# Gathering values and denominators into full rows, and carrying the key mask in the keys' stacks, in a three-attention block

### Which function is being tuned?

```python
mod = cond_global @ adaLN_W + adaLN_b                     # nine rows per sample: shift, scale, gate for three parts
x_norm = _ln(x, norm1_w) * (1 + sc_msa) + sh_msa          # layer 0, self-attention with rope and a 128 x 128 mask
x = x + g_msa * (_attn(q, k, v, attn_mask) @ attn_out_W)
xc = _ln(x, normc_w) * (1 + sc_x) + sh_x                  # layer 0, cross-attention on the 77 context tokens
qc, kc, vc = xc @ cq_W, cond_tokens @ ck_W, cond_tokens @ cv_W
x = x + g_x * (_attn(qc, kc, vc, cond_kv_mask) @ co_W)    # a mask of 77 keys for each sample
x = x + g_mlp * mlp(_ln(x, norm2_w) * (1 + sc_mlp) + sh_mlp)
# layer 1: x + (attention(ada_ln(x), ada_ln(ctx)) @ Wp + bp), cross-attention without a mask

def _attn(q, k, v, mask):
    s = einsum('bqhd,bkhd->bhqk', q, k) / sqrt(HD)
    a = softmax(where(mask, s, finfo.min), axis=-1)
    return einsum('bhqk,bkhd->bqhd', a, v)
```

### What does the change do?

Four things are altered.

1. The columns of `vz` are laid out differently for p = 1 (denominators first), so that in the bank the values of p = 1 stand in the rows in which p = 0 has its denominators. VectorE's `read_out` then picks with a column of ones and zeros (`lower`): two multiplications and two multiply-adds on 128 x 128 give `vv`, all values in 128 full rows, and `dd`, all denominators. A shuffle of `dd` (each row r takes row r xor 8) gives `den`. All are 128 x 128.
2. The output projection is one matmul for a group in stages 1 and 2 and one for a sample in stage 3, with a dense weight `wo`, loaded in 48 pieces where there were 24. "o" and "o2" are put in the same slot in stages 1 and 2.
3. The key mask of stage 2 lies in the keys' stack: row 3 of each head in a free slot, against a one in the queries' stack. Two small DMAs for a group (`bring_keys`) put it into `parts`, and `bring_stack` of the keys waits for them. The maxima's DMA now moves 128 rows into 16 partitions, zeros behind the three maxima, and so clears the one before the transposed scores. The mask matmuls of L499 go. After stage 2 GpSimd resets the row once (`empty_keys`).
4. The MLP's gated values get buffers of their own.

```diff
@@ setup: weights of the output projection
-                rows = ins[name].rearrange("(p g a e) n -> g a e p n", p=2, g=4, a=2)
+                rows = ins[name].rearrange("(p g a e) n -> g a p e n", p=2, g=4, a=2)
                 for g in range(4):
                     for a in range(2):
-                        load(c.wo[32 * g + 16 * a:32 * g + 16 * a + HD, n, :, :], rows[g, a])
+                        at = 32 * g + 16 * a
+                        for p in range(2):
+                            load(c.wo[at + HD * p:at + HD * p + HD, n, :], rows[g, a, p])
@@ setup: VectorE and PE
-            v.memset(c.wo[:], 0.0).then_inc(cleared, 1)
+            v.tensor_copy(c.parts[:, 0, 7, :], c.fourth[:, 0:1].broadcast_to([128, NT]))
+            v.tensor_copy(c.parts[:, 1, 7, :], c.first_three[:, 0:1].broadcast_to([128, NT]))
...
+            for b in range(G):
+                m = t.matmul(c.ps_nat[0][:, SC * b:SC * b + SC], c.spread[0:B, b, :], c.key_rows[0:B, :],
+                             start=b == 0, stop=b == G - 1, skip_group_check=True)
+            v.tensor_copy(c.key_sets[:], c.ps_nat[0][:, 0:NC])
@@ Plan
-            first, second = (LEAD + 17, LEAD + 19) if i < NG - 2 else (LEAD + 16, LEAD + 17)
...
+            if i < 2 * NG:
+                self.add(self.late, b + LEAD + (17 if i < NG - 2 else 16), ("o", i))
+                self.add(self.late, b + LEAD + (17 if i < NG - 2 else 16), ("o2", i))
@@ out_part
-                    for p in parts:
-                        m = t.matmul(bank[:], wo[:, p, :], c.ot[:, i % 2, p, :], start=p == 0, stop=p == 1)
+                    m = t.matmul(bank[:], c.wo[:, i // NG, :], c.ot[:, i % 2, :], start=True, stop=True)
@@ natural
-                if i // NG == 1:
-                    for h in range(2):
-                        kept = c.ps_nat[h][:, 0:4 * nk].rearrange("p (g k) -> p g k", g=4)
-                        t.matmul(kept, c.eye_bf[:, step % B:step % B + 1].broadcast_to([128, S]),
-                                 c.key_rows[:].unsqueeze(1).broadcast_to([128, 4, nk]),
-                                 start=False, stop=True, skip_group_check=True).then_inc(nat_full, 1)
@@ read_out
-                v.stream_shuffle(c.den[:, step % 2, :], bank[:, 0:2 * S], DEN_ROWS).then_inc(den_here, 1)
-                v.tensor_copy(c.vv[:, step % 2, :], bank[:, 0:2 * S]).then_inc(po_read, 1)
+                low, up, here = c.lower[:, 0:1], c.lower[:, 1:2], step % 2
+                first, second = bank[:, 0:S], bank[:, S:2 * S]
+                v.tensor_scalar(c.dd[:, here, :], second, low, None, ALU.mult).then_inc(picked, 1)
+                v.tensor_scalar(c.vv[:, here, :], second, up, None, ALU.mult).then_inc(picked, 1)
+                dve.wait_ge(picked, 3 * step + 1)
+                v.scalar_tensor_tensor(out=c.dd[:, here, :], in0=first, scalar=up, in1=c.dd[:, here, :], op0=ALU.mult, op1=ALU.add).then_inc(picked, 1)
+                dve.wait_ge(picked, 3 * step + 2)
+                v.scalar_tensor_tensor(out=c.vv[:, here, :], in0=first, scalar=low, in1=c.vv[:, here, :], op0=ALU.mult, op1=ALU.add).then_inc(po_read, 1)
+                dve.wait_ge(picked, 3 * step + 3)
+                v.stream_shuffle(c.den[:, here, :], c.dd[:, here, :], DEN_ROWS).then_inc(den_here, 1)
@@ normalise
-                p.tensor_tensor(c.ot[:, i % 2, :, S * j:S * j + S], c.vv[:, step % 2, :].rearrange("q (p n) -> q p n", p=2),
-                                c.den[:, step % 2, :].rearrange("q (p n) -> q p n", p=2), ALU.mult).then_inc(out_ready, 1)
+                p.tensor_tensor(c.ot[:, i % 2, S * j:S * j + S], c.vv[:, step % 2, :], c.den[:, step % 2, :], ALU.mult).then_inc(out_ready, 1)
@@ SyncE
-                sp.dma_start(qst[7 * (1 - i % 2):128:24, i % 3, :, S * j:S * j + S], c.mt[:, step % 2, :]).then_inc(max_here[step % 2], 16)
+                sp.dma_start(qst[7 - 6 * (i % 2):128:8, i % 3, :, S * j:S * j + S], c.mt[:, step % 2, :]).then_inc(max_here[step % 2], 16)
+
+            def bring_keys(i):
+                g = i - NG
+                for p in range(2):
+                    sp.wait_ge(stacked[1][p][(i - 1) % 3], 64 * ((i - 1) // 3 + 1))
+                for p in range(2):
+                    sp.dma_start(c.parts[64 * p + 3:64 * p + 64:8, 1, 7, 0:NC], c.key_sets[8 * g:8 * g + 8, :]).then_inc(keyed, 16)
...
+                if x == 1 and t == 0 and i // NG == 1:
+                    sp.wait_ge(keyed, 32 * (i - NG + 1))
...
-        c.nm = sb("nm", [S, 2, 3 * H], BF16)
+        c.nm = sb("nm", [S, 2, 128], BF16)
```

More of the change, by code:

```diff
@@ L29 @@
 SLOTS = 8
-DEN_ROWS = [16 * (r // 16) + HD + r % HD for r in range(32)]
+DEN_ROWS = [r ^ HD for r in range(32)]
 VEC_ROW = {"L0_xcond_adaLN_b": 0, "L1_xcond_bss_q": 9, "L1_xcond_bss_kv": 11, "L0_xcond_norm1_w": 13,
@@ L107, in _ @@
             v.memset(c.vz[:], 0.0)
-            v.memset(c.parts[:, 0], 0.0)
-            v.memset(c.parts[:, 1], 1.0)
+            v.memset(c.parts[:], 0.0)
             v.memset(c.nm[:], 0.0).then_inc(steps, 1)
@@ L176, in _ @@
             t.transpose(c.turned_mask[0:SC, S:2 * S], c.key_rows[:], c.eye_bf[:]).then_inc(mask_ps, 1)
+            for b in range(G):
+                m = t.matmul(c.ps_nat[0][:, SC * b:SC * b + SC], c.spread[0:B, b, :], c.key_rows[0:B, :],
+                             start=b == 0, stop=b == G - 1, skip_group_check=True)
+            m.then_inc(mask_ps, 1)
             pe.wait_ge(cond_t, 2)
@@ L385, in out_part @@
                         t.matmul(bank[:, D * b:D * b + D], c.xt[:, S * n:S * n + S], c.eye[:], start=b == 0, stop=False, skip_group_check=True)
-                        for p in range(2):
-                            m = t.matmul(bank[:, D * b:D * b + D], c.ot[:, i % 2, p, S * b:S * b + S], c.wo[:, 2, p, :],
-                                         start=False, stop=p == 1 and b == G - 1, skip_group_check=True)
+                        m = t.matmul(bank[:, D * b:D * b + D], c.ot[:, i % 2, S * b:S * b + S], c.wo[:, 2, :],
+                                     start=False, stop=b == G - 1, skip_group_check=True)
                 if 1 in parts:
@@ L919, in _, with empty_keys @@
                     at_slot.setdefault(slot_of(PER * i) - LEAD + r, []).append((which, i, x))
+            def empty_keys():
+                for q in range(2):
+                    pool.wait_ge(stacked[1][q][(2 * NG - 1) % 3], 64 * ((2 * NG - 1) // 3 + 1))
+                p.tensor_copy(c.parts[:, 1, 7, :], c.first_three[:, 0:1].broadcast_to([128, NT])).then_inc(emptied, 1)
             for slot in slots:
+                if slot == MLP_SLOT:
+                    empty_keys()
                 if even(unit_at(slot + 4)):
@@ L958, in store @@
                 sp.dma_start(out[G * g:G * g + G].rearrange("b s d -> s b d"), c.part[:, g % 2, :].rearrange("p (b d) -> p b d", b=G)).then_inc(stored[g % 2], 16)
+            key_slots = {slot_of(PER * i) - LEAD + 7: i for i in range(NG, 2 * NG)}
             starts = {0: ((6, 0, (0, 1, 2)), (7, 0, (3, 4, 5)), (8, 0, (6, 7)), (9, 1, (0, 1, 2)), (10, 1, (3, 4, 5)), (11, 1, (6, 7))),
@@ L984, in _ @@
                     bring_max(unit_at(slot + 3) // 2)
+                if slot in key_slots:
+                    bring_keys(key_slots[slot])
                 for i, x, t in at_slot.get(slot, []):
```

56 lines of the change are left out of this document (36 added, 20 removed).

### What does the profiler show before the change?

The page is one execution under the profiler, slowest core; times in us unless marked ns, Lnnn a source line. Parts: engine busy times, 40 slices in busy tenths (PEclk is TensorE's granted clock), DMA queues, the critical chain, the costliest instruction groups (busy, mean ns, idle before and its releaser), DMA issues.

```text
span 1307.3 us, 42601 instructions
## 1 busy us (share of the span) xinstructions
PE 1182.8 (90%) x16674; PEld 655.9 (50%) x16674; DVE 736.2 (56%) x1613; ACT 887.2 (68%) x1527; POOL 898.4 (69%) x1798
## 2 busy tenths in 40 slices
PE   2778889889888889999999999899998999999998
PEld 1434544444444444555555554344443566666666
DVE  5346677677666665666666664222224666666653
ACT  0235666666666556778778776777876788888765
POOL 0176786786787666777777752556877888888742
PEclk9889899999999899999999998899999899999888
DMA  3475455355354434564554550000023566666650
GB/s 98 117 165 101 74 97 100 71 98 101 69 100 85 85 56 79 84 105 79 88 97 78 97 98 15 1 1 1 4 49 53 85 114 112 117 117 117 109 98 28
DMA packets 147256, 105.84 MB, mean 81 GB/s; under 512 B 25049, under 2 KB 146802, under 8 KB 147058
## 3 DMA queue, kind: packets, MB, share of 16 engines
q1 hardware_dynamic: 147058, 103.12, 44.2%
HBM read 9.08 MB, written 4.19 MB: 10 GB/s over the span
## 4 chain that ended last, share of the span: by engine, by line
PE 59%; POOL 17%; ACT 9%; issue 8%; SPq 2%; DMA 2%; DVE 1%; POOLq 0%; ACTq 0%
PE ps_po L546 10%; PE ps_st L525 6%; PE ps_nat L491 5%; PE ps_pj L438 5%; PE ps_pj L416 4%; PE ps_pj L421 4%; ACT p L798 4%; PE ps_st L558 4%; PE ps_po L567 4%; PE ps_pj L381 4%; PE ps_nat L499 3%; POOL ht L906 3%; POOL ht L901 2%; PE ps_pj L429 2%; POOL ot L862 2%
## 5 line engine op out<-in xcount | busy, mean ns | idle before, releaser
L628 DVE TENSOR_REDUCE negmax<-ps_nat 128x8 f32<-128x616 f32 (+1 forms) x384 | 361.0, 940 | 196.2 <-PE ps_nat L491 109.5
L798 ACT ACTIVATE p<-ps_st 128x1024 f32<-128x1024 f32 (+1 forms) x256 | 260.5, 1018 | 200.5 <-PE ps_st L525 198.3
L546 PE MATMUL ps_po<-p,vz 77*32 77x128 f32 (+1 forms) x6144 | 256.7, 287 | 2.5 <-DVE mt L636 1.1
L862 POOL TENSOR_TENSOR ot<-vv,den 128x256 f32<-128x256 f32 x192 | 139.4, 726 | 150.1 <-ACT den L786 150.0
L798 ACT ACTIVATE p<-ps_st,key_bias 77x1024 f32<-77x1024 f32 x128 | 141.8, 1108 | 70.5 <-PE ps_st L525 70.5
L546 PEld LDWEIGHTS ps_po<-p,vz 77*32 77x32 f32 (+1 forms) x6144 | 149.5, 112 | 41.1 <-issue 4.8
L525 PE MATMUL ps_st<-stacks 64*77 64x128 bf16 (+1 forms) x3072 | 158.3, 224 | 7.6 <-ACT p L798 6.6
L491 PE MATMUL ps_nat<-stacks 64*128 64x77 bf16 (+1 forms) x3072 | 134.9, 210 | 4.8 <-DMA stacks<-parts 3.3
L491 PEld LDWEIGHTS ps_nat<-stacks 64*128 64x128 bf16 x3072 | 78.3, 97 | 116.1 <-issue 101.7
L874 POOL TENSOR_TENSOR whole<-whole,parts 128x512 f32<-128x512 f32 x96 | 98.6, 1027 | 54.4 <-ACT parts L733 54.3
L525 PEld LDWEIGHTS ps_st<-stacks 64*77 64x77 bf16 (+1 forms) x3072 | 104.7, 110 | 49.4 <-issue 28.0
...
## 6 DMA issues: line engine op xcount, KB each, us to landing
stacks<-parts SPq DMA_DIRECT2D x512, 128.0 KB, 3.2
stacks<-parts SPq DMA_DIRECT2D x256, 77.0 KB, 2.6
...
stacks<-mt SPq DMA_DIRECT2D x192, 12.0 KB
...
```

The lines of the kernel that those rows point to most:

```text
L546: m = t.matmul(c.ps_po[step % 2][32 * g:32 * g + 32, S * p:S * p + S], c.vz[0:nk, i % 2, step % G, g, at:at + 32], c.p[0:nk, hh, S * g:S * ...
L628: v.tensor_reduce(c.negmax[:, step % 2, :].rearrange("p (h q g) -> p h q g", h=2, q=2)[:, :, p, :], c.nat_pair[:].rearrange("p (h n) -> p ...
L798: a.activation(c.p[0:nk, 2 * p:2 * p + 2, :].rearrange("p h n -> p (h n)"), c.st_pair[0:nk, :], ACT.Exp, bias=bias).then_inc(exped, 1)
L862: p.tensor_tensor(c.ot[:, i % 2, :, S * j:S * j + S], c.vv[:, step % 2, :].rearrange("q (p n) -> q p n", p=2), c.den[:, step % 2, :].rearr ...
```

### How long did it take before?

| what | value |
|---|---|
| median of three runs | 1305.03 us (1298.3 to 1306.19) |
| the profiled execution, its own time | 1309.05 us |
| its span | 1307.3 us |
| mean granted TensorE clock | 0.961 |
| PE busy | 90% |
| POOL, ACT, DVE busy | 69%, 68%, 56% |

### Faster or slower?

Change in run time: -4.2%.

The changed kernel takes 1245.97 us (median of 4 runs, 1245.06 to 1254.71), the kernel before 1303.22 (4 runs beside it, 1298.3 to 1306.19): a ratio of 0.958, interval 0.953 to 0.963, or 57 us less. Forecast were 1240 and a range of 1219 to 1272.

What follows compares the result with a forecast made beforehand. PE's work was taken to bound stages 2 and 3, and PE's work plus 2.5 us of waiting stage 1. Terms -7 - 50 - 13 - 2 + 6.5 = -65.5 us took the median 1305.03 to 1240, range 1219 to 1272.

Steps and rivals of the forecast that it cites:

- Mask matmuls and projection on PE: Stage 2, PE: mask matmuls gone, 3.7 us a round, half the output projection, 1.06; floor from 20.0 to 15.3 us.
- Stage 2's round: Stage 2: round from 20.0 to 16.9 us, 16 rounds, 50 us less; bounds 59 and 38.
- `read_out`: VectorE, each of 192 steps: from 0.85 to 1.4 us, 0.57 more, with PSUM operations at 0.28 us each.
- Rival 2: VectorE becomes the bound in stages 2 and 3, 1.2 us more for a step; 1273 us, chance 0.15.
- Stage 1: Stage 1: shorter `normalise` on POOL brings L511 0.54 us earlier in 13 or so rounds; 7 us less, bounds 0 and 14.
- Stage 3: Stage 3: half the output projection goes on PE, 0.88 us a round, 16 rounds; 13 us less, bounds 16 and 7.
- Setup: Setup: 48 loads of `wo` at 0.30 us for 24 at 0.34, and mask work; 6.5 us more, bounds 3.8 and 8.5.
- The maxima's DMA: SyncE: issue left at 0.78 us for 128 rows into 16 partitions; bounds 0.6 and 2.08.
- Rival 4: SyncE becomes the bound in stages 2 and 3, with 2.08 us for a maxima's DMA issue; 1392 us, chance 0.05.
- Rival 3: Everything packs: stage 2 round 16.2 us, all 1.06 in stage 1, 16 in stage 3, setup +4; 1216 us, chance 0.13.
- Rival 5: Stage 2: granted clock falls to 0.77, PE's floor is 19.9 us, nothing won there; 1289 us, chance 0.05.
- The signs of being wrong: Stage 2's PE waiting mostly for VectorE's maxima, SyncE without waits in a round, or clock leaving 1.00 in steady rounds.

Runs made afterwards that it cites:

- Experiment 1: The changed kernel with only the gathering of values and denominators: mask matmuls back, three-part maxima, no keys' DMAs; 1277.1 us, ratio 0.979.
- Experiments 3 to 6: The changed kernel with none, one, two (as changed) or four keys' DMAs a round in stage 2: 1233.6, 1229.4, 1246.0 and 1273.7 us.
- Experiment 7: The changed kernel with one more 128x128 reading of PSUM on VectorE in every `read_out`, result unused; 1250.9 us, ratio 0.961.
- experiment 8: The changed kernel with a 128x32 product more on GpSimd after each `normalise`, result unused; 1253.9 us, ratio 0.964.
- The keys' row alone: The changed kernel with the old `read_out`, projections and `normalise`, keeping the keys' mask in the stacks; 1267.7 us, ratio 0.974.
- Experiment 9: The changed kernel with the 48 loads of `wo` issued on ScalarE's queue instead of SyncE's; 1234.8 us, ratio 0.949.

### Why the prediction held, and where its terms were off

The forecast was 6 us under the median, and the sign and mechanism of the main steps were right. That the sum came so close is in part luck: -65.5 said and -63.7 measured hide 19 us too much in stage 2 against 11 us too little in stage 1 and 7.6 us that had no term.

- **Mask matmuls and projection on PE: right.** PE's work in a round of stage 2 is 14.8 us, "floor 15.3" was said, and the scores stand 0.15 to 0.16 us apart where the mask stood, when PE needn't wait for ACT. Experiment 1 shows that without this part stage 2 stays on PE.
- **Stage 2's round: the step that failed.** I took 16.9, "between 16.6 and 17.2"; the mean is 17.9 over 16 rounds (286.3 / 16), outside even the bound of 17.6, so -30.6 instead of -50. 3 us of the 19 are the base: 16 times 20.0 was said for before, and it took 316.8. Two things the prediction left out make up the rest, and how they share it isn't settled.
  - The order of the queue. I had added up SyncE's work (16.4; measured 16.2 in one round, 17.81 - 2.6 = 15.2 over 13 rounds) and asked whether the keys' landing is covered, not who stands behind their issues. The stacks and the keys' DMAs stand ahead of maxima that are ready and that PE wants next. PE waited 10.0 us for the maxima's DMA in 13 rounds and 29.7 us in all, 2.3 a round. Experiments 3 to 6 show that the issues matter: with one keys' DMA instead of two PE waits 1.5 us a round instead of 2.3, and the time falls by 17 us.
  - The clock. I took a steady round at 1.00. Over the 13 rounds it was 0.93, and PE's work was 201.75 / 13 = 15.5 us a round instead of 14.8. With four keys' DMAs this part is nearly all of the loss.
- **`read_out`: right.** 1.23 to 1.40 us, 1.4 said. The spacing is 0.26 us, so my 0.28 from the gated addition was the right row, not the 0.40 of L687. The section on the errata in the Trainium skill's "VectorE: DVE Perf Modes" gave an estimated 1.23; the trace agrees, since the shortest `read_out` took 1.23 and the others 1.38 to 1.40. Experiment 7 shows that VectorE doesn't bind: 1.04 us more for it in a round gave PE no more idle time. Rival 2 fell.
- **Stage 1: mechanism right, size too small.** Steady rounds went from 24.58 to 23.90, 0.68 us where 0.54 was said, about 9 us in 13 rounds, and experiment 8 took it back by GpSimd alone. The other 9 are rounds that were longer before. The stretch from 413 to 491 us, before and after:

```profile
413.00:491.00 78.00, 65.80 (x1209) 34.56 (x1209) 48.75 (x96) 45.57 (x80) 52.57 (x105) 0.93 0.43 75
```
```profile
413.00:491.00 78.00, 67.63 (x1354) 36.86 (x1356) 60.47 (x151) 48.78 (x92) 55.18 (x120) 0.98 0.52 92
```

  The granted clock is 0.93 before and 0.98 after. In the kernel before there were such rounds of 26 us at 214 and 313 us too. The keys' row alone kept all of this, the gather alone took 12.4 us. My steady round of the earlier trace rows had a clock of 1.00 and stood for 13, of which some were not like it. Why the clock was lower there before than after isn't shown.
- **From the first copy to group 0: left out.** 7.6 us less, for which I had no term. The clock from 90 to 140 us was 0.83 before and 0.93 after; this fits the sign, but it isn't shown that it is the cause.
- **Stage 3: the sum right, by another way.** -14.6 with the end, -13 and a part of the 2 said. The quick round is 16.34, not 16.9, on PE's work: 1.41 us less than before, where 0.88 was priced. Where the surplus comes from isn't traced. But single rounds are much longer, up to the 20.01 of the window above, in which the clock was 0.91, and the mean of the first nine is 17.1. Versions with the same program in stage 3 had 16.5 to 17.1 there, so half a us of that mean is one execution's own. (A sentence of the prediction calls L387's 0.44 us that of two samples; it is one sample's, as it says next, and the term is built on that.)
- **Setup: a sized term.** +9.0 where 6.5 was said, just above the bound of 8.5. The term was the price of a half-size load: 0.34 us, as for the whole one, not 0.30. Experiment 9 gives the worth of moving the whole queue of 48 loads: 11 us of the time.
- **The maxima's DMA.** 0.61 us, below the 0.78 that I left, so four of them give SyncE 0.7 us of a round back. Rival 4 had 2.08 and fell in its price. Its mechanism is in part what stage 2 shows, but as the order of the queue and not as a full one: the queue waits 2.6 us a round. The Trainium skill, "DMA: Bandwidth & Descriptors", section "Why a DMA increments its semaphore by 16 and not by 1", has more engines take part now, which fits a shorter issue for more rows, but no run shows that it is the reason.
- **Rival 3** (16.2 in stage 2) is near the quick round of 16.42 that appears once the queue is shorter. **Rival 5** had stage 2's gain lost to the clock. It fell in its size, but a part of it is there: 0.93 over the 13 rounds, 0.98 before, and 0.84 over 688 to 761 us.
- **The signs of being wrong.** PE doesn't wait mostly for VectorE's maxima (3.6 of 29.7 us). SyncE still waits in a round. The clock did leave 1.00 in stage 2, not in the quick rounds but in the mean; this sign came true in part, and it was the term that the sum had left out.
